# A router that goes through eight batch rows once instead of four rows twice

### What does this kernel compute?

```python
xf = layernorm(x).reshape(4096, 256)
probs = softmax(xf @ gate_w.T)                    # [4096, 8]
order = argsort(-probs)                           # stable
p_sorted = take_along_axis(probs, order)
k_idx = argmax((cumsum(p_sorted) >= 0.9).at[:, -1].set(True))
select_prefix = arange(8) <= k_idx
R_sorted = where(select_prefix, p_sorted - rank, -1e9)   # rank 1..8
```

### What does the change do?

The loop of two turns is gone: buffers hold all eight batch rows, SyncE issues the eight loads in a row, and VectorE measures row b + 1 and then normalises row b. TensorE transposes row b and then multiplies row b - 1 by the gate. VectorE copies the eight logits after the last row is normalised, and does the softmax and the ordering once, for 32 tiles. In place of the four passes over all pairs there are fourteen comparisons straight into one matrix, which GpSimd has cleared: for each expert "at least" against the experts before it and "greater" against those behind it. SyncE's queue instead of ScalarE's stores the rows. The groups of the ring are ordered as TensorE now takes them; there are four buffers for the transposed rows, as before.

```diff
-        FOUR, TURNS = 4, B // 4
-        X = [R.sb(f"x{s}", [NT, D]) for s in streams]
-        gt, eq, bp = (R.sb(n, [T4, E_, E_]) for n in "greater equal before_by".split())
-        groups = [(("xT", s, k), "S") for s in streams for k in range(KD)] + [(("logits", s), "V") for s in streams]
+    T8, RING = B * NT, 4
+        X = [R.sb(f"x{b}", [NT, D]) for b in range(B)]
+        ahead, bp = (R.sb(n, [T8, E_, E_]) for n in "ahead before_by".split())
+        groups = []
+        for b in range(B + 1):
+            groups += [(("xT", b, k), "S") for k in range(KD) if b < B]
+            groups += [(("logits", b - 1), "V")] if b else []
...
             @block.sync
-                with sp.Fori(0, TURNS) as t:
-                    for s in streams:
-                        sp.wait_ge(*normed.prev(t, NT * (s + 1)))
-                        sp.dma_start(X[s][:], xb[t * FOUR + s]).then_inc(x_in[s].sem, 16)
+                for b in range(B):
+                    sp.dma_start(X[b][:], xb[b]).then_inc(x_in[b], 16)
+                    if b == 0:
+                        sp.dma_start(gw[:], A["gate_wT"].rearrange("(k p) e -> p k e", p=P)).then_inc(w_in, 16)
...
+                sp.wait_ge(rows_ready, 1)
+                for b in range(B):
+                    sp.dma_start(gb[b], XG[b]).then_inc(stored, 16)
...
             @block.vector
+                measure(0)
+                for b in range(B):
+                    if b + 1 < B:
+                        measure(b + 1)
+                    normalize(b)
+                for b in range(B):
+                    logits(b)
...
-                    nc.vector.tensor_tensor(gt[:], other, own, ALU.is_gt).then_inc(*step.up())
-                    then(nc.vector.tensor_tensor(eq[:], other, own, ALU.is_equal))
-                    then(nc.vector.tensor_tensor(eq[:], eq[:], tri[:].unsqueeze(1).broadcast_to([P, T4, E_, E_]), ALU.mult))
-                    then(nc.vector.tensor_tensor(gt[:], gt[:], eq[:], ALU.add))
-                    nc.vector.tensor_reduce(rank[:], gt[:], AX, ALU.add).then_inc(*step.up())
-                    then(nc.vector.tensor_tensor(bp[:], gt[:], other, ALU.mult))
+                for e in range(E_):
+                    own = lambda n: prob[:, :, e:e + 1].broadcast_to([P, T8, n])
+                    if e:
+                        nc.vector.tensor_tensor(ahead[:, :, e, 0:e], prob[:, :, 0:e], own(e), ALU.is_ge).then_inc(ordered, 1)
+                    if e + 1 < E_:
+                        nc.vector.tensor_tensor(ahead[:, :, e, e + 1:E_], prob[:, :, e + 1:E_], own(E_ - 1 - e), ALU.is_gt).then_inc(ordered, 1)
+                v.wait_ge(ordered, 2 * (E_ - 1))
+                nc.vector.tensor_reduce(rank[:], ahead[:], AX, ALU.add).then_inc(*step.up())
+                then(nc.vector.tensor_tensor(bp[:], ahead[:], pairs(prob.unsqueeze(2)), ALU.mult))
...
             @block.tensor
-                with pe.Fori(0, TURNS) as t:
-                    for s in streams:
-                        pe.wait_ge(*normed.at(t, NT * (s + 1)))
+                for b in range(B + 1):
+                    if b < B:
+                        pe.wait_ge(normed, NT * (b + 1))
                         for k in range(KD):
...
-                    for s in streams:
-                        pe.wait_ge(*ring.moved(t, ("xT", s, KD - 1)))
-                        bank = ring.take(pe, t, ("logits", s))
+                    if b:
+                        c = b - 1
+                        pe.wait_ge(*ring.moved(0, ("xT", c, KD - 1)))
+                        bank = ring.take(pe, 0, ("logits", c))
```

More of the change, by code:

```diff
@@ L742, in router_phase @@
     R = Store(nc, "router")
+    T8, RING = B * NT, 4
     with R.stack:
-        FOUR, TURNS = 4, B // 4
-        streams = range(FOUR)
-        X = [R.sb(f"x{s}", [NT, D]) for s in streams]
[L747 to L752, removed]
@@ L753, in router_phase @@
-        vare, rstd = ([R.sb(f"{n}{s}", [NT]) for s in streams] for n in ("vare", "rstd"))
-        lg, zz, ex, rank, prec, sel, q = (R.sb(n, [T4, E_]) for n in "logits shifted exps rank before selected priority".split())
-        mx, sm, rc = (R.sb(n, [T4]) for n in "max sum inverse".split())
-        gt, eq, bp = (R.sb(n, [T4, E_, E_]) for n in "greater equal before_by".split())
+        X = [R.sb(f"x{b}", [NT, D]) for b in range(B)]
+        rows = R.sb("row", [T8, ROW])
+        XG = [rows[:, b * NT:(b + 1) * NT, :] for b in range(B)]
@@ new lines, in router_phase @@
+        XT = [R.sb(f"xT{i}", [KD, S]) for i in range(RING)]
+        halves = [R.sb(f"halves{b}", [NT, 6]) for b in range(B)]
+        stats = [R.sb(f"stats{b}", [NT, 2]) for b in range(B)]
+        vare, rstd = ([R.sb(f"{n}{b}", [NT]) for b in range(B)] for n in ("vare", "rstd"))
+        lg, zz, ex, rank, prec, sel, q = (R.sb(n, [T8, E_]) for n in "logits shifted exps rank before selected priority".split())
+        mx, sm, rc = (R.sb(n, [T8]) for n in "max sum inverse".split())
+        ahead, bp = (R.sb(n, [T8, E_, E_]) for n in "ahead before_by".split())
@@ L757, in router_phase @@
         gw = R.sb("gate_w", [KD, E_])
-        tri = R.sb("earlier", [E_, E_])
         zero = R.sb("zero", [SLOTS, ROW])
-        groups = [(("xT", s, k), "S") for s in streams for k in range(KD)] + [(("logits", s), "V") for s in streams]
+        groups = []
+        for b in range(B + 1):
+            groups += [(("xT", b, k), "S") for k in range(KD) if b < B]
+            groups += [(("logits", b - 1), "V")] if b else []
         ring = Ring(R.banks(), groups, R.sem("bank_full"), {"V": R.sem("emptied_V"), "S": R.sem("emptied_S")})
-        w_in, tri_ready, zeroed, dummies = R.sem("gate_in"), R.sem("tri_ready"), R.sem("zeroed"), R.sem("dummy_rows")
@@ L763, in router_phase @@
[L763 to L772, removed]
+        w_in, zeroed, dummies, cleared = R.sem("gate_in"), R.sem("zeroed"), R.sem("dummy_rows"), R.sem("ahead_cleared")
@@ L773, in router_phase @@
+        x_in = [R.sem(f"x_in{b}") for b in range(B)]
+        stored = R.sem("stored")
+        step = Sig(R.sem("vector_step"), 0)
+        stat = Sig(R.sem("stats_ready"), B * NT)
+        normed, pstep, rs = R.sem("x_normed"), R.sem("pool_step"), R.sem("rstd_ready")
+        shifted, expd, rows_ready, ordered = R.sem("logits_shifted"), R.sem("exp_ready"), R.sem("rows_ready"), R.sem("ahead_ready")
         xb = K.x2_d[0:N, :].rearrange("(b t p) d -> b p t d", p=P, t=NT)
@@ L777, in _ @@
             def _(sp):
-                sp.dma_start(gw[:], A["gate_wT"].rearrange("(k p) e -> p k e", p=P)).then_inc(w_in, 16)
-                with sp.Fori(0, TURNS) as t:
-                    for s in streams:
-                        sp.wait_ge(*normed.prev(t, NT * (s + 1)))
-                        sp.dma_start(X[s][:], xb[t * FOUR + s]).then_inc(x_in[s].sem, 16)
+                for b in range(B):
+                    sp.dma_start(X[b][:], xb[b]).then_inc(x_in[b], 16)
+                    if b == 0:
+                        sp.dma_start(gw[:], A["gate_wT"].rearrange("(k p) e -> p k e", p=P)).then_inc(w_in, 16)
                 sp.wait_ge(zeroed, 1)
@@ L785, in _ @@
                 sp.dma_start(K.x2_d[N:N + CAP, :].rearrange("(t p) d -> p t d", p=P), zero[:, :, 0:D]).then_inc(dummies, 16)
+                sp.wait_ge(rows_ready, 1)
+                for b in range(B):
+                    sp.dma_start(gb[b], XG[b]).then_inc(stored, 16)
                 sp.wait_ge(dummies, 32)
+                sp.wait_ge(stored, 16 * B)
             @block.gpsimd
@@ L790, in _ @@
                 nc.gpsimd.memset(zero[:], 0.0).then_inc(zeroed, 1)
[L791 to L795, removed]
-                    for s in streams:
-                        rstd_on_pool(nc, pool, t, K, stats[s], vare[s], rstd[s], 1e-5, stat, pstep, rs)
-                    pstep.close(), rs.close()
+                nc.gpsimd.memset(ahead[:], 0.0).then_inc(cleared, 1)
@@ L800, in _ @@
+                for b in range(B):
+                    hold(pool, K.pool_passed, *stat.at(0, (b + 1) * NT))
+                    nc.gpsimd.tensor_scalar(vare[b][:], stats[b][:, :, 1], 1e-5, None, ALU.add).then_inc(pstep, 1)
+                    pool.wait_ge(pstep, b + 1)
+                    nc.gpsimd.tensor_tensor(rstd[b][:], vare[b][:], K.half[:, 0:NT], ALU.pow).then_inc(rs, 1)
             @block.vector
             def _(v):
-                credit(v, normed, ring.emptied["V"])
-                v.wait_ge(tri_ready, 2)
@@ new lines, in _, with then, measure, normalize @@
+                credit(v, ring.emptied["V"])
+                def then(ins):
+                    ins.then_inc(*step.up())
+                    v.wait_ge(*step.now(0))
+                def measure(b):
+                    v.wait_ge(x_in[b], 16)
+                    layernorm_stats(nc, v, 0, K, X[b], halves[b], stats[b], step, stat)
+                def normalize(b):
+                    v.wait_ge(rs, b + 1)
+                    for i in range(NT):
```

(80 more changed lines are left out.)

### What does the profiler show before the change?

The page is one execution under the profiler, slowest core; times in us unless marked ns, Lnnn a source line. Parts: engine busy times, 40 slices in busy tenths (PEclk is TensorE's granted clock), DMA queues, the critical chain, the costliest instruction groups (busy, mean ns, idle before and its releaser), DMA issues.

```text
span 2094.4 us, 34308 instructions
## 1 busy us (share of the span) xinstructions
PE 1647.5 (79%) x10403; PEld 1324.9 (63%) x10403; DVE 1324.5 (63%) x3630; ACT 859.9 (41%) x2284; POOL 800.5 (38%) x675
## 2 busy tenths in 40 slices
PE   7698231476673889898988988978898899989888
PEld 3487231454453668777867866856786687668667
DVE  7378467511475865775685587568558757756855
ACT  3344020021113653482473366337336634823733
POOL 5167210166323630551262074146207405512630
PEclk9665555588796999999999999989999999999999
DMA  5543410254235000000100100220010001001001
GB/s 161 124 133 111 163 41 0 55 114 65 62 121 185 21 12 31 22 22 21 42 22 11 52 21 11 87 60 22 11 52 21 11 11 42 22 21 42 21 11 51
DMA packets 108284, 110.51 MB, mean 53 GB/s; under 512 B 16669, under 2 KB 103441, under 8 KB 108081
## 3 DMA queue, kind: packets, MB, share of 16 engines
q1 hardware_dynamic: 66544, 65.78, 10.5%
q10 hardware_dynamic: 35392, 33.71, 4.8%
q0 software_dynamic: 6144, 8.52, 2.4%
HBM read 68.92 MB, written 39.08 MB: 52 GB/s over the span
## 4 chain that ended last, share of the span: by engine, by line
PE 48%; DVE 10%; issue 5%; ACT 4%; SPq 1%; POOL 0%; ACTq 0%; DVEq 0%; DMA 0%; POOLq 0%; PEldq 0%
PE layer_bank L124 10%; PE layer_bank L125 10%; PE layer_bank L126 10%; PE layer_bank L2120 4%; PE layer_bank L2093 4%; PE layer_bank L2107 4%; ACT layer_scores L1941 2%; PE layer_bank L2016 2%; DVE layer_o L1763 1%; DVE layer_o L1764 1%; PE layer_bank L2034 1%; PE layer_bank L2000 1%; DVE layer_ss L1725 1%; PE layer_bank L2044 1%; DVE layer_scores L1693 1%
## 5 line engine op out<-in xcount | busy, mean ns | idle before, releaser
L1626 POOL TENSOR_TENSOR layer_along_t<-layer_along_t,layer_scores 128x1024 f32<-128x1024 f32 x64 | 173.9, 2718 | 345.3 <-DVE layer_scores L1694 340.1
L1941 ACT ACTIVATE layer_scores<-layer_scores,layer_nmax 128x256 f32<-128x256 f32 (+1 forms) x512 | 240.1, 475 | 63.2 <-DVE layer_nmax L1790 63.2
L1790 DVE CUSTOM_DVE_ANT_0 layer_scores<-layer_bank,layer_mask 128x256 f32<-128x256 f32 (+1 forms) x512 | 169.8, 387 | 51.3 <-PE layer_bank L2093 46.2
L124 PE MATMUL layer_bank<-layer_wqkv_high,layer_hT 128*128 128x512 f32 x384 | 159.8, 416 | 33.8 <-DVE layer_wqkv_low_r L1679 23.7
L2107 PE MATMUL layer_bank<-keep_ident,layer_scores 128*128 128x128 f32 x896 | 134.8, 291 | 49.9 <-DVE layer_o L1764 24.0
L1972 ACT ACTIVATE layer_scores<-layer_bank,layer_b_g 128x512 f32<-128x512 f32 x96 | 65.9, 687 | 245.3 <-PE layer_bank L126 245.3
L2107 PEld LDWEIGHTS layer_bank<-keep_ident,layer_scores 128*128 128x128 f32 x896 | 101.0, 146 | 93.4 <-issue 35.8
L125 PE MATMUL layer_bank<-layer_wqkv_low_r,layer_hT 128*128 128x512 f32 x384 | 154.5, 402 | 0.0
L126 PE MATMUL layer_bank<-layer_wqkv_high,layer_oT 128*128 128x512 f32 x384 | 154.3, 402 | 0.0
L1645 POOL TENSOR_TENSOR layer_scores<-layer_scores,layer_rden 128x256 f32<-128x256 f32 (+1 forms) x128 | 103.1, 826 | 133.4 <-DVE layer_rden L1737 133.4
L124 PE MATMUL layer_bank<-layer_hT,layer_w_high 128*128 128x512 f32 (+1 forms) x352 | 140.5, 399 | 14.3 <-DVE layer_oT L1778 14.3
(11 more groups left out here) (330 smaller groups left out, 4382.0 us busy)
## 6 DMA issues: line engine op xcount, KB each, us to landing
layer_y<-y SPq DMA_DIRECT2D x18, 512.0 KB, 3.8
mlstm_m<-running_max SPq DMA_DIRECT2D x16, 512.0 KB, 6.9
layer_along_t<-x SPq DMA_DIRECT2D x16, 512.0 KB, 4.6
y<-layer_o ACTq DMA_DIRECT2D x16, 512.0 KB, 3.5
out<-layer_along_t ACTq DMA_DIRECT2D x16, 512.0 KB, 3.9
expert_rows<-router_row ACTq DMA_DIRECT2D x8, 528.0 KB, 4.6
first_ctx<-ctx SPq DMA_DIRECT2D x8, 512.0 KB, 8.8
nrm_x<-x SPq DMA_DIRECT2D x8, 512.0 KB, 9.0
```

Of the source, the lines that this page charges most:

```text
L124: nc.tensor.matmul(out, wh, dh, start=start, stop=False)
L1626: nc.gpsimd.tensor_tensor(T1[i][:], T1[i][:], T2[i], ALU.add).then_inc(*roped.up())
L1790: ins = nc.vector.tensor_tensor_reduce(SM[k % RB][:, c, own, :], psum[:, own, :], mask[:, own, :], -1.0, 3.0e38, ALU.add, ALU.min, nmax[k ...
L1941: ins = nc.scalar.activation(x, x, ACT.Exp, bias=nmax[k % RB][:, c:c + 1], scale=-1.0, accum_out=den[k % RB][:, c:c + 1])
```

### How long did it take before?

| | us |
|---|---|
| median of 3 runs | 2097.67 (2092.22 to 2102.13) |
| the profiled execution's own time | 2096.33 |
| its span in the profile | 2094.4 |
| TensorE busy in the span | 1647.5 (79%) |
| VectorE busy in the span | 1324.5 (63%) |
| ScalarE busy in the span | 859.9 (41%) |
| GpSimd busy in the span | 800.5 (38%) |

### What was predicted before the run?

The barrier-closed router stage was taken as the limit: 254 us, then 22 (low clock) or 12 (high), then about 16, ending at 293 or 282 instead of 304. Saving 11 to 22 us, leaning low: 2085 us, range 2074 to 2093.

### What happened to the run time?

The edit saved 0.59% of the run time.

Ten runs of each kernel gave 2085.19 us after (2076.68 to 2090.15) and 2098.38 us before (2088.52 to 2102.64). The ratio is 0.9941, 95% interval 0.9923 to 0.9960: 12.4 us faster, between 8.4 and 16.2. The profiled execution's span went from 2094.4 to 2081.4 us.

A forecast was written before the change was run, and what follows sets the result against it.

The forecast's parts named there:

- through all eight rows at about 254 us: Router: VectorE, measuring a row in 1.8 us and normalising it in 1.3 us from 229.2, is done at about 254.
- held in row 4: Router: TensorE starts near 234 and stops in row 4 until about 254, as the first logits' bank is emptied late.
- the low clock: Router, favoured case: TensorE at granted clock 0.50, 22 us of work left after about 254, ending at 276.
- the high one: Router, other case: TensorE at granted clock 1.00, 12 us of work left after about 254, ending at 266.
- The price of the high clock: Router, TensorE: sixteen gate matmuls take some 1.6 us at granted clock 1.00, against 3.3 us at 0.50.
- three and a half turnings: Router, TensorE: transposes of batch rows left after about 254 us, 1.6 us each, beside five groups of gate matmuls.
- the chain would take about 16 us: Router, VectorE behind the last logits: once at double width, about 16 us, where 12.6 us stood twice.
- The term for the fourteen comparisons: Router, VectorE's ordering: fourteen narrow comparisons of about 0.3 us each.
- the eight stores would end with the chain: Router's end: stores of 4.3 MB at 360 GB/s want about 14 us behind the probabilities, ending with VectorE's work.
- the sum at the low clock: Router stage ends at 293 instead of 304 us, 11 us less; at the high clock 282, 22 us less.
- The feared slowdown: Router: first load lands late in the shared queue and low-clock TensorE waits for banks every row: about 2100 us; slower 0.03.
- nothing overlapped before: Router before the change, about 224 to 304 us: VectorE and TensorE take turns on four batch rows, twice, without overlap.

### Why was the prediction right?

The main cause of the measured 12.4 us (8.4 to 16.2) is that the router stage, from its first DMA issue to the first instruction of the next phase, became 9.9 us shorter, 79.8 to 69.8 us in the traces. Nearly all of that is VectorE's chain, the softmax and the ordering behind the last copied logits: 24.8 us in two turns before, 15.0 us in one piece after. With the four passes over all pairs put back in the new kernel the chain was 6.2 us longer; ordered in two halves it was 3.6 us longer; together that is the difference of 9.8. The other changes cancel: the last logits were copied 2.1 us earlier, and the stores ended the stage 2.0 us later behind the chain.

This is read from the traces. In the time alone the split can't be seen: with the fourteen narrow comparisons put into the old kernel it took 2096.81 and 2094.65 us, within its noise, though the stage was 72.4 and 71.4 us. Where the stage changed more, the time went with it: a kernel with a stage 26.6 us shorter than before was 28 us faster (23 to 34).

The forecast was 2085 us, and 2085.19 us were measured. Its steps:

- That VectorE would be through all eight rows at about 254 us: it was at 253.8.
- That TensorE would be held in row 4, by a PSUM bank whose logits VectorE copies only after the last row: it was, for 1.17 us.
- That TensorE would stay at the low clock and end at 276 us, with 266 at the high one. The granted clock was 0.50 throughout, and the last logits were copied from 276.80 us on. This is where the gain expected of the overlap went. Before, TensorE worked 14.3 + 17.4 = 31.7 us in the two turns, the faster parts behind 32 transposes in a row; after, with sixteen gate matmuls of 8 columns after every eight transposes, it took 43.2 us, from 233.59 to 276.76, of which 2.3 us were waits. That used up the overlap but for 2.1 us. Shown by experiment: with the gate made eight times wider, 64 columns in each gate matmul, the clock rose to 1.00 and the stage took 65.2 us. TensorE also started 1.4 us later there, behind more loads, but behind the held bank, where neither kernel waits, the wide gate came back to 1.00 in its third row and the narrow one stayed at 0.50 for 22.8 us. With the logits also copied early, so that no bank held TensorE, it stayed at 1.00 from its second row of gate matmuls on, and the stage took 53.2 us.
- The price of the high clock was loose, and nothing came to rest on it. The prediction read some 1.6 us for sixteen gate matmuls at 1.00 out of a window; the logits of the kernel before came 1.79 us apart there. Its own terms, five such groups and three and a half turnings of 1.6 us, add up to 13.6 us and not to 12. At the low clock they add up to the 22 us that it states, against 22.8 measured.
- That the chain would take about 16 us: 15.0. The term for the fourteen comparisons was too large, 14 x 0.3 = 4.2 us against 2.96: comparisons that do not wait for each other follow closer than one lasts (0.39 us long, the next one starts 0.31 us later).
- That the eight stores would end with the chain, at 293 us: they ended the stage 2.3 us behind VectorE, at 294.29. With the four passes back VectorE ended after them, so of its 6.2 us only 4.1 reached the stage.
- The stage came out 9.9 us shorter, where 11 was the sum at the low clock. From the 2097.67 us that stood before, 11 us less is 2086.7; for the other 1.7 us of the forecast the prediction names no term.
- That forecast and measurement agree to 0.2 us is luck. The interval is about 4 us wide to either side, the span outside the stage was 3.0 us shorter in this pair of traces and differs by 9 us between traces of one unchanged kernel, and a piece of it was not in the forecast: the first gather of the expert phase, two phases on, started 1.6 us sooner after its indices.
- The feared slowdown, that eight loads in one queue make the first land late, did not come: VectorE started 4.00 us after the first row's load was issued (228.48 - 224.48), against 3.96 before (229.16 - 225.20). Before, the gate's load went ahead of it, 0.76 us earlier.
- That nothing overlapped before was said too strongly, though no term rests on it: TensorE began to transpose at 237.95 us, and VectorE normalised until 241.70.

The Trainium skill, "TensorE: Matmul & The Clock Gate", section "What's actually happening", says that "the default state is throttled, and activity releases the throttle". The trace agrees for an idle TensorE: 0.50 before every turn. For a busy one it does not: in the kernel after TensorE was recorded busy for 22.76 of 22.80 us and stayed at 0.50.

The Trainium skill, "VectorE: DVE Perf Modes", section "The TRN2 errata — SBUF-src ops pay a fixed extra latency per instruction", gives (N + 151) / 0.96 ns for a 32-bit addition of two tensors with N elements in a partition. The trace agrees for a single one (1.22 us at 1024 elements, 0.42 at 256). Fourteen of the widths of the comparisons would be 4.1 us by it, an estimate; 2.96 us were measured, as they overlap.

### What carries over to other kernels?

Before pricing an overlap, look at the granted clock in the stretch as it will be, not as it was: with sixteen short matmuls between every eight transposes TensorE's part grew from 31.7 to 43.2 us, and the overlap gave 2.1 us. A chain that every engine waits for is worth shortening by what its instructions cost one by one (fixed costs, passes), until something else ends last; here the stores took 2 us of it. When the effect is near the noise of a long kernel, compare the stage within the traces and say separately what the time can resolve.

### What did the runs show that was not expected?

- Matmuls of 64 columns cost hardly more than those of 8 (3.51 and 3.42 us for sixteen at granted clock 0.50, 1.90 and about 1.79 at 1.00), and with them the clock rose. Widening a matmul with columns that nobody reads took 4.6 us off the stage.
- With the wide gate, a wait of 7.35 us for a PSUM bank brought the clock down to 0.50, and two rows later it was back at 1.00; waits of 0.3 to 0.4 us in each row did not bring it down. In the kernel before it fell with no wait at all, in gate matmuls of 8 columns (0.72 from 248 to 250 us and then 0.50, TensorE busy throughout).
- GpSimd's first gather, two phases behind the change, started 0.94 us after its indices instead of 2.54 to 3.56 us, by a wait that the profile does not name. What it waited for was not tried.
- The rest of the span, outside the router, varied by 9 us between traces of the same unchanged kernel (2005.8 to 2014.6).
